# Filler products on TensorE ahead of the attention, in its first three turns, and in two waits of the expert stage

## What was changed

Before the wait for the last position weights TensorE runs 10 products of the 128x128 identity with itself. In turns -2, -1 and 0 it runs 3 of them ahead of every second step (12 a turn). In the expert stage it runs 28 ahead of the wait for the weights, and 20 ahead of the wait for the first normalised batches. They go to banks of PSUM that hold nothing at that time (6 in the attention, 7 in the expert stage), and nobody waits for them.

```diff
@@ attention_layer, TensorE
                     mm.then_inc(pos_turned, 1)
+                def fill(n):
+                    for _ in range(n):
+                        e.matmul(bank[6][:, 0:128], ident[:, :], ident[:, :], start=True, stop=True)
+
+                fill(10)
                 e.wait_ge(pos_copied, NH)
                 e.wait_ge(s_v, 11)
@@
                 def turn(t):
                     for i in range(8):
+                        if t.k <= 0 and i % 2 == 0:
+                            fill(3)
                         if i % 2 == 0 and t.has(1):
                             score_free(t, i)
@@ expert_layer, TensorE
+                def fill(n):
+                    for _ in range(n):
+                        e.matmul(bank[7][:, 0:128], ident[:, :], ident[:, :], start=True, stop=True)
+
                 e.wait_ge(s_id, 2)
+                fill(28)
                 e.wait_ge(s_w, 16 * 8)
@@
                 e.wait_ge(s_a, E)
                 e.wait_ge(s_v, E + 2)
+                fill(20)
```

## The computation

```python
h = tok_ref(x, filt, W_k, b_k)                       # windowed filter, relu: 8 batches x 248 tokens x 64 a core
h = h + attn_ref(layernorm(h), Wqk, Wv, Wpos, bpos, Wproj, bproj, gating)
h = h + ffn_ref(layernorm(h), wr, br, w1, b1, w2, b2)
h = h + recurrent_ref(layernorm(h), W_fused, W0, W1, P0, P1)
h = h + expert_ref(layernorm(h), Wg, bg, W1, b1, W2, b2)

def attn_ref(x, ...):                                # 8 heads of 8 channels
    patch = softmax(q @ k.T * scale)
    pos = softmax((rel @ Wpos.T + bpos).transpose(2, 0, 1))
    attn = (1 - g) * patch + g * pos[None]
    attn = attn / attn.sum(-1)
    return (attn @ v) @ Wproj.T + bproj

def expert_ref(x, ...):                              # 8 experts, hidden 256, the top 2 weighted by a softmax
    for e in range(E):
        h = relu(x @ W1[e].T + b1[e])
        out = out + combine[..., e:e + 1] * (h @ W2[e].T + b2[e])
```

## Baseline

| | before |
|---|---|
| time, median of 3 runs | 1946.28 us (1936.06 to 1948.49) |
| profiled execution: its time, its span | 1943.16 us, 1941.4 us |
| spans of the eight cores | 1928.8 to 1941.4 us |
| granted TensorE clock, mean of each core | 0.901 to 0.906 |
| TensorE busy | 1632.9 us (84%) |
| VectorE, ScalarE, GpSimd busy | 708.0, 461.5, 453.3 us |

### Profiler output for the unedited kernel

One profiled execution on the slowest core, in us unless ns is written; L12 is line 12 of the kernel. 1 busy time (PEld: TensorE's weight loads), 2 busy tenths in 40 slices (PEclk: granted clock), 3 DMA queues, 4 the chain that ended last, 5 costly groups with the idle time before them and its releaser, 6 DMA issues. The chain is left out here.

```text
span 1941.4 us, 87081 instructions; the slowest of 8 cores (1928.8 to 1941.4 us)
## 1 busy us (share of the span) xinstructions
PE 1632.9 (84%) x38481; PEld 1033.1 (53%) x38481; DVE 708.0 (36%) x2417; ACT 461.5 (24%) x2065; POOL 453.3 (23%) x708
## 2 busy tenths in 40 slices
PE   4479725657999999999999989999999999999598
PEld 1245413334665666566666656666656656665442
DVE  2635356862233332323233322333233333323243
ACT  1124314001222222222222212222221222222144
POOL 0000011404331313233231413233331314131010
PEclk8569756557999999999999999999999999999689
DMA  1000000010000000000000000000000000000100
GB/s 29 0 1 2 5 1 9 15 27 14 7 9 9 8 8 8 9 7 9 8 9 9 8 8 8 9 9 9 8 8 8 9 8 8 8 8 6 25 1 11
DMA packets 48790, 17.58 MB, mean 9 GB/s; under 512 B 35638, under 2 KB 48006, under 8 KB 48414
## 3 DMA queue, kind: packets, MB, share of 16 engines
q1 hardware_dynamic: 48414, 12.01, 3.2%
HBM read 5.93 MB, written 1.47 MB: 4 GB/s over the span
## 5 line engine op out<-in xcount | busy, mean ns | idle before, releaser
L1789 PE MATMUL rec_bank<-rec_state,rec_h_diag 128*4 128x128 f32 x7968 | 311.1, 273 | 23.1 <-ACT rec_h_diag L1612 5.5
L1836 PE MATMUL rec_bank<-rec_state_turned,rec_y_diag 128*4 128x128 f32 x7936 | 279.0, 273 | 19.0 <-DVE rec_state_turned L1597 13.1
L1512 POOL COPY rec_h_cols<-rec_h_diag 128x16 f32<-128x16 f32 x248 | 52.3, 211 | 960.0 <-PE rec_bank L1801 959.9
L1749 PE MATMUL rec_bank<-rec_c_own,rec_d_row 128*32 128x32 f32 (+8 forms) x4984 | 227.7, 270 | 19.0 <-DVE rec_d_row L1706 18.8
L1789 PEld LDWEIGHTS rec_bank<-rec_state,rec_h_diag 128*4 128x4 f32 x7968 | 179.4, 86 | 81.1 <-ACT rec_h_diag L1612 71.6
L1836 PEld LDWEIGHTS rec_bank<-rec_state_turned,rec_y_diag 128*4 128x4 f32 x7936 | 168.5, 86 | 66.5 <-DVE rec_y_diag L1695 46.0
L1461 POOL TENSOR_TENSOR rec_c_own<-rec_c_raw,rec_sel_row 128x512 f32<-128x512 f32 (+15 forms) x256 | 184.7, 731 | 0.2 <-POOL rec_w_end L1470 0.2
L1602 ACT ACTIVATE rec_h_row<-rec_bank 16x128 f32<-16x128 f32 x248 | 66.3, 267 | 455.8 <-PE rec_bank L1808 455.8
L1749 PEld LDWEIGHTS rec_bank<-rec_c_own,rec_d_row 128*32 128x32 f32 x4984 | 104.8, 108 | 82.1 <-DVE rec_d_row L1706 36.2
L1602 ACT ACTIVATE rec_y_row<-rec_bank 8x64 f32<-8x64 f32 x248 | 53.0, 214 | 369.6 <-PE rec_bank L1858 369.6
L1706 DVE TENSOR_TENSOR rec_d_row<-rec_bank,rec_slope_rows 128x128 f32<-128x128 f32 x248 | 72.4, 292 | 135.7 <-PE rec_bank L1853 75.4
(11 more groups left out here) (365 smaller groups left out, 2542.9 us busy)
## 6 DMA issues: line engine op xcount, KB each, us to landing
rec_d_rows<-rec_d_row SPq DMA_DIRECT2D x992, 2.0 KB
rec_y_rows<-rec_y_row SPq DMA_DIRECT2D x248, 2.0 KB
rec_h_rows<-rec_h_row SPq DMA_DIRECT2D x248, 8.0 KB
tok_xin<-in_x_dram SPq DMA_DIRECT2D x2, 512.0 KB, 5.3
rec_ab_col<-between_ab SPq DMA_DIRECT2D x2, 512.0 KB
rec_c_raw<-between_c_windows SPq DMA_DIRECT2D x64, 8.0 KB
moe_wr<-in_L_ffn_W_dram SPq DMA_DIRECT2D x2, 512.0 KB
tab_p_all<-between_ab SPq DMA_DIRECT2D x1, 512.0 KB, 5.9
```

The lines of the kernel that those rows point to most:

```text
L1749: mm = e.matmul(bank[q][grp(j), 32 * (k + lo):32 * (k + hi)], drow[:, t % 2, 32 * j:32 * j + 32], Cm[q][:, SLOTS[k] + lo:SLOTS[k] + hi, :] ...
L1789: mm = e.matmul(psP[low(j, 4), :], hdiag[:, own:own + 4], SM[par][:, hf, 2 * j + u, :], start=(j > 0 and hf == 0 and u == 0), stop=(hf == ...
L1836: e.matmul(psB[low(2 * hf + v, 4), :], ydiag[:, v, 4 * u:4 * u + 4], SMT[par][:, 2 * u + v, hf, :], start=(u == 0), stop=False)
```

## On the chip

Run time stayed within half a per cent, down by 0.49%.

Over ten runs of each kernel on the same chips the median is 1928.26 us (1924.3 to 1945.1) with the change and 1939.84 us (1934.98 to 1948.49) before; the ratio is 0.9951, 95% interval 0.9931 to 0.9971. The kernel became faster by 0.5%, some 9.5 us (0.0049 x 1939.84), about half of the 21 us forecast. The forecast of 1925 us was counted from a median of three runs, 1946.28 us; the ten runs put the kernel before 6.4 us lower, and that, not the size of the gain, brought 1925 so near to the 1928.26 measured: the nearness is luck.

A forecast was written before the change was run, and what follows sets the result against it. The prediction took TensorE's chain at the lower clock as the bound in both places. Net gains of 12 us in the attention and 9 us in the expert stage, in all 21 to 22 us, gave 1925 us, range 1914 to 1942.

The forecast's parts named there:

- The first turns are slow by the clock, not by their work: Attention: turn -1 takes 17.4 us at granted clock 0.50, a turn with work in every stage 14.0 us at 1.00.
- 16 fillers of 0.5 us take 7 us and delay the turns by 4: Ahead of the attention's first transposes: 7 us of fillers where TensorE idled 1.94 us, about 4 us net delay.
- Turns -1 and 0 take 12 us each and turn 1 takes 14, 16 us gained: Attention at full clock: 12 us per turn against 17.4, turn 1 14 against about 19; 16 us gained, 12 net.
- 28 fillers fill the wait for the weights and delay by 2 us; the turning saves 5: Expert stage: fillers last about 10 us in the 10.45 us wait, delay 2 us; the 12 us weight turning saves 5.
- Transposes, gate and first products save 6 us behind the 20 fillers: Expert stage: 20 fillers (5 us) fit the 6.57 us wait; work behind them, at half clock before, saves 6 us.
- The other side: Both stages: clock stays low or falls back; fillers push the chain about 5, 4, 4 us, turns 3: 1962 us.

## Review

### Why the prediction was right about the direction and twice too large

The forecast was 1925 us, range 1914 to 1942, with a chance of 0.52 for faster by over 1%; measured were 1928.26 us, faster by 0.5%, which had a chance of 0.43. The cause was foreseen, the size was not: 9.5 us came of the 21 forecast. That 1925 lies so near is luck, as it was counted from 1946.28 us, and ten runs put the kernel before at 1939.84.

**The main cause of the measured gain** is TensorE's clock in the attention's first turns (its turns run from -2 to 10): the fillers inside turns -2 to 0 hold it up. Time at half clock from the end of the position transposes over the score turns fell from 58.8 to 21.5 us (means of the eight cores), and that stretch from 129.5 to 122.3 us. With those fillers left out and the 10 in front kept, the clock fell after some 7 us and only 1.2 us of the gain remained; with the 10 left out and those kept, all of it was there (8.9 us). The expert stage adds less: 126.2 us before, and 121.0, 124.4 and 122.6 us in the three kernels that have both groups of its fillers. Fillers of the attention alone gave a ratio of 0.9978 (0.9954 to 1.0002), those of the expert stage alone 0.999 (0.9969 to 1.001), both 0.9951 (0.9931 to 0.9971); by time alone neither part stands clear of no change, and it is the traces that place the gain.

The Trainium skill says the same of the cause, in "TensorE: Matmul & The Clock Gate", section "What's actually happening": the lower clock is the default, and activity of the engine releases it. The traces agree: in all eight kernels the granted clock was at every time either 0.50 or 1.00 of 2.4 GHz, and in the expert stage it rose during the 28 fillers, when TensorE ran nothing else (a mean of 0.73 over their 8.7 us).

Point by point:
- *The first turns are slow by the clock, not by their work.* Right. With the clock up throughout (three more fillers at the end of turns -2 to 0, and fillers in turn 1) turn 0 took 12.9 us against 17.6 and turn 1 14.8 against 19.7, not far from the 12 and 14 forecast for them at full clock.
- *16 fillers of 0.5 us take 7 us and delay the turns by 4.* A little too dear: they took 4.99 us on the slowest core, since the clock rose under them; the first real products of the turns came 2.9 us later (1.9 to 4.8).
- *Turns -1 and 0 take 12 us each and turn 1 takes 14, 16 us gained.* This step missed, and it cost the most. Turn -1 gained 5.3 us as forecast (20.4 to 15.1, with most of turn -2 in it), but turn 0 only 2.1 and turn 1 only 2.7, 10.1 us in all. The clock did not stay up: it was low for 6.6 us of turn 0 and 10.2 us of turn 1. It fell where the change has no fillers. At the end of turn -1 TensorE idled 1.34 us for the last maxima, and on all eight cores the clock fell there; with three fillers ahead of that wait it fell on none. And turn 1 has no fillers at all, though the prediction gave it the full clock. That the missing fillers are the reason is shown by the kernel that adds them: ratio 0.9885 (0.9857 to 0.9913), no time at half clock in turns 0 and 1 on any core. How much of the further 2.2 us of turn 1 (17.0 to 14.8) is due to fillers in it and how much to those at the end of turn 0 was not tried. Net of the delay the attention gave 7.2 us instead of 12.
- *28 fillers fill the wait for the weights and delay by 2 us; the turning saves 5.* Half right. In the four kernels that have 28 the first weight product came 0.7 to 1.7 us later than before (11.0 us after the last recurrent product), and the turning of the weights took 8.0, 10.5, 10.1 and 9.9 us against 12.1, a mean gain of 2.5. The fillers end 0.4 to 3.8 us too early, TensorE idles, and on 19 of the 32 cores traced the clock falls (behind gaps of 1.2 to 3.8 us; on the other 13 it stayed up behind gaps of 0.4 to 2.8 us, so the gap's length alone does not decide); with 40 of them the turning took 7.1 us on all eight cores, but the first weight product came 13.0 us after the last recurrent one.
- *Transposes, gate and first products save 6 us behind the 20 fillers.* Half right. The transposes nearly halved (2.77 to 1.54 us), but the stretch from them to the first second-layer product gained only 2.6 to 3.1 us (13.4 to 10.8 and less), and in the mean the clock was low for 3.3 to 5.7 us of it. The clock is not all that is missing: on three cores, one of the kernel with more attention fillers and two of the one with 40 in the expert stage, it stayed up through the whole stretch, which took 9.9 us, so full clock is worth some 3.5 us there and not 6. TensorE idles in it for VectorE (0.77 us) and ScalarE (1.27 us) in the changed kernel; that other engines' work bounds the rest was not tried.
- *The other side: the clock does not rise, or falls back at once, and each filler costs 0.5 us, 1962 us.* It did not come: the clock rose in every kernel with fillers.

The sum by stage, 7.2 us and for the expert stage a mean of 3.5 us over three kernels (5.2, 1.8 and 3.6) instead of 9, is 10.7 us; the timed runs say 9.5 with an interval of 5.6 to 13.4 us (0.0029 and 0.0069 of 1939.84).

The same page of the Trainium skill, "TensorE: Matmul & The Clock Gate", tells in "HAM oscillation — how this bites in real kernels" of a kernel whose clock falls at every wait for a transfer, so that each next burst starts slow. The pattern is the same here, but the waits are shorter: the page's example has waits of 3 to 5 us, while in these traces the clock fell behind a wait of 1.34 us for VectorE, at the end of turn -1, on 27 of the 32 cores traced with fillers in turns -2 to 0 and none ahead of this wait, and stayed up on 5.

The recurrent layer gave nothing back. In the profiled execution of the changed kernel it took 5.6 us more than before, but with the expert stage's fillers alone, which come behind it, it took 5.9 us less, and over eight kernels it scattered from 1373.0 to 1386.4 us.

### What to carry to other kernels

Fillers pay by the stretch they hold the clock in, not by raising it once (8.9 us against 1.2 here): look at the granted clock just behind every wait that has none, and on every core, because the same bare wait of 1.34 us cost most cores half clock for part of the next turn (15.5 us) and left others at full clock (12.9 us). A filler costs little inside a wait and is paid for where there is none: 12 in a turn that had the full clock anyway made it 14.8 us instead of 13.3. Where a wait outlasts the fillers the gain is uncertain: 28 kept the clock on 13 of 32 cores, 40 on all eight. Where the expected gain is half a per cent, sum the stages from traces of several executions; a single pair of traces can show 5 us lost in a part that nobody touched.

### What the runs showed of the hardware that was not expected

- The recurrent layer's same 1.4 ms of instructions differed by 13 us (mean of eight cores) between executions. Time at half clock in it differed too, 28.0 to 39.5 us, and the longest execution had the most of it; but the shortest (1373.0 us) had 34.1, so the clock is not all of the scatter.
- The same wait of TensorE, 1.34 us for VectorE's last maxima behind the same products, was followed by half clock on 27 cores and by full clock on 5. What tells them apart stays open.
- In three of the four kernels with 28 fillers ahead of the expert weights the first weight product came 1.3 to 1.7 us later than before although the fillers had ended before the weights landed. In those traces the last of the eight weight transfers was also issued later, 9.3 to 9.7 us after the last recurrent product against 8.0. In the changed kernel itself it was 8.1. What delays it was not tried.
